# A selective-scan block between two quantised layers: fills spread over slots 24 to 54, first column of B by its own DMA

## The chip, the cores and the metric

The kernel runs on one core of one Trainium2 chip. The metric is the device time of one execution in microseconds (us), lower is better. The kernel before takes 4778.97 us, the median of three runs (4774.72 to 4779.82).

## The reference

The input is x of shape (4, 2048, 512) in float32. Three residual layers follow one another:

```
x = x + 0.5 * ffn(layernorm(x))            # x and the weight put on a 6-bit grid in blocks of 32, 512x512 product, bias
x = x + mamba(layernorm(x))
x = x + 0.5 * ffn(layernorm(x))

mamba(x):                                  # D_INNER = 1024 channels, 16 states
    x_proj, z = split(rmsnorm(x) @ W_in)
    xc = silu(causal_conv4(x_proj))
    dt_raw, B, C = split(xc @ W_x)         # 1 + 16 + 16 columns
    dt = softplus(dt_raw * w_dt + b_dt);   A = -exp(A_log)
    h[t] = exp(dt[t] * A) * h[t-1] + dt[t] * B[t] * xc[t]      # for each channel and state
    y[t] = sum over states of h[t] * C[t]
    return ((y + xc * D) * silu(z)) @ W_out + x
```

## The kernel before

**Blocks, chunks, slots.** The 8192 tokens are cut into 16 blocks of 512 (`BT`), the four sequences in turn. A block has 8 chunks of 128 channels (`CH`), a chunk 16 states, taken as 8 pairs (`PAIRS`). One pair of one chunk is a slot: 64 slots a block, slot m is pair q = m % 8 of chunk k = m // 8. In a slot ScalarE (ACT) writes the decays exp(dt*A) of the next pair to PSUM (line 619), GpSimd (POOL) writes `bx` = u * B of the next pair (line 491), VectorE (DVE) scans 2 x 512 columns (line 1059) and multiplies by C (line 1036), and TensorE (PE) adds the products up in `ys` with an identity matrix (line 784). `bx` and the decays have two buffers, the products four (`PRODS`).

**Three stages at once.** While block b is scanned, the first stage prepares block b+1 and the last stage finishes block b-1. Every step of them has a slot, and each engine takes its steps in the order that `walk` and the engine's `slot` function write out; engines wait for one another by semaphores alone. An engine that waits holds up all that stands behind it.

- First stage, four tiles of 128 tokens, one every 7 slots (`PRE_STEP`), the first at slot offset `AHEAD`, -11, so 11 slots before its block: load x (offset 0), statistics on DVE (2), inverse root on POOL (3), normalise on ACT (4), largest value, bias and block scale (5), reciprocal on DVE (6), rounding on POOL (7), transpose (8), copy (9), product (10), residual and statistics on DVE (13), second norm's eight small POOL operations (14), normalise on ACT (15), transpose, copy (16, 17).
- Then 16 fills, products of `W_in` with the normalised tokens: eight x (one per chunk) and eight z, at the slots of `IN_SLOT`. x of even chunks and z of odd chunks go to the PSUM bank `xb`, the others to the bank of the first stage (`in_bank`). One slot after a fill ACT copies it out (four operations for an x, one for a z); three slots after an x DVE does the convolution (three operations). SiLU runs in batches (`SILU_SLOT`, `Z_SILU_SLOT`), each between two table loads of ACT. Eight small products make dt_raw, B and C (`PROJ_SLOT`); SyncE stores them to DRAM at slot 56 and loads them back, spread over all partitions, from slot 57 on, B pair by pair behind the last use of the pair.
- Last stage, four tiles, one every 8 slots (`POST_STEP`): output product in two halves (slots 3 and 4, and every 8 on), residual (7), inverse root (8), normalise (12), bias (13), rounding (15), transpose (16), product (17), residual `post_last` (19), store.

**State between blocks.** The state that a sequence carries is folded into column 0 of B: `carry_in` on POOL multiplies the kept state by the first decay, scales B's column 0 by u's, adds them and writes column 0 of all 16 rows; ACT's `first_column` makes the first decay and then overwrites dt's column 0 with a large number, so that the scan forgets what stood before. For chunk 0 POOL first waits for all eight pairs of the new B and copies its column 0 aside (`first_b`, line 467).

**The gate.** In slots with q = 2 DVE adds xc * D to `ys` of the chunk before and multiplies by z (lines 1014, 1019). PE's sums of a new chunk (`SUMS`, pairs 0 and 1 in q = 3) wait for it, since `ys` is one bank. In a slot PE takes the sums first, then the first stage's parts, then the last stage's.

Functions that the steps below touch: `pre_part`, `carry_in`, `next_pair`, `first_column`, `next_decays`, `bank_read`, `add_pair` and the `slot` functions of PE, ACT and POOL.

## Time and profile before

| | before |
|---|---|
| median of 3 runs | 4778.97 us |
| profiled execution | 4778.5 us |
| its span | 4776.7 us |
| DVE busy | 4298.0 us (90%) |
| PE busy | 3991.7 us (84%) |
| POOL busy | 3521.1 us (74%) |
| ACT busy | 2855.6 us (60%) |
| mean granted TensorE clock | 0.924 of full |
| DMA, mean | 59 GB/s |

The span is the time from the first to the last instruction; 1.8 us of the profiled execution lie outside it. Busy shares are means over a start without scans (the first 210 us), sixteen blocks of some 285 us and an end of some 65 us. Where a wait is named, the view shows the engine that stood idle, the instruction that it could not start, and the event that came last before it started. An instruction that waits for several semaphores is put down to one of them.

### The profile page before, as it was taken

How to read it: one execution, taken by the hardware profiler on the slowest of the kernel's cores; microseconds unless marked ns; L12 is line 12 of the kernel's file. 1: busy time of each engine (PE TensorE's matmuls, PEld its weight loads, DVE VectorE, ACT ScalarE, POOL GpSimd, SP SyncE). 2: the span in 40 equal slices, each digit the busy share in tenths (PEclk: the TensorE clock that was granted, in tenths of full speed). 3: DMA queues.
4: the chain of work that ended last, by engine and by line, in shares of the span. 5: the costliest groups of instructions: out<-in, count | busy, mean ns of one | idle time of the engine just before them, and what ended most of it. 6: DMA issues, size and time to landing. Idle time of an engine off the chain costs nothing. (4 is left out here: it accounts for less than half of the span.)

```text
span 4776.7 us, 37547 instructions
## 1 busy us (share of the span) xinstructions
PE 3991.7 (84%) x9232; PEld 1700.7 (36%) x9232; DVE 4298.0 (90%) x3568; ACT 2855.6 (60%) x5589; POOL 3521.1 (74%) x3194
## 2 busy tenths in 40 slices
PE   4678797978989798897978989797897978879676
PEld 1233343433334243343434334343343433334232
DVE  3499999899999999989999998989999999999995
ACT  1466666656665666666656666666666666666552
POOL 2286968778686786968778686886868778696784
PEclk8889898989999899998989999898998989999898
DMA  2302012120121212012121211212012120211200
GB/s 57 111 24 98 25 42 91 38 100 27 59 72 42 95 31 100 27 40 91 40 98 31 79 48 47 91 36 98 29 36 96 40 93 31 92 39 40 78 18 13
DMA packets 123337, 279.79 MB, mean 59 GB/s; under 512 B 20576, under 2 KB 20576, under 8 KB 123120
## 3 DMA queue, kind: packets, MB, share of 16 engines
q1 hardware_dynamic: 123120, 277.41, 17.6%
q8 instruction: 74, 1.21, 0.1%
q14 instruction: 143, 1.17, 0.1%
HBM read 242.72 MB, written 34.64 MB: 58 GB/s over the span
## 5 line engine op out<-in xcount | busy, mean ns | idle before, releaser
L491 POOL TENSOR_TENSOR bx<-u,b_all 128x1024 f32<-128x1024 f32 x1024 | 2412.4, 2360 | 709.6 <-DVE hs L1059 684.1
L1059 DVE TENSOR_TENSOR_SCAN hs<-hs,bx 128x1024 f32<-128x1024 f32 x1024 | 2343.1, 2288 | 229.8 <-ACT hs L619 149.8
L784 PE MATMUL ys<-prod,ident 128*128 128x512 f32 x4096 | 2011.7, 632 | 535.7 <-DVE zs L1019 452.7
L784 PEld LDWEIGHTS ys<-prod,ident 128*128 128x128 f32 x4096 | 798.1, 201 | 1608.4 <-issue 951.7
L619 ACT ACTIVATE hs<-dt,neg_a 128x512 f32<-128x512 f32 x2048 | 1331.6, 682 | 33.1 <-ACT states L615 0.2
L1036 DVE TENSOR_TENSOR prod<-hs,c_all 128x1024 f32<-128x1024 f32 x1024 | 1246.5, 1217 | 15.2
L615 ACT ACTIVATE states<-hs 128x2 f32<-128x2 f32 x1022 | 173.8, 170 | 1116.7 <-DVE prod L1036 1113.1
L748 PE MATMUL post_bank<-w_out,zs 128*128 128x512 f32 x1024 | 461.9, 594 | 13.7 <-DVE post_x L921 11.3
L748 PE MATMUL xb<-xnT,w_in 128*128 128x512 f32 x1024 | 464.2, 596 | 5.4 <-ACT zs L682 4.1
L748 PE MATMUL pre_bank<-xnT,w_in 128*128 128x512 f32 x1024 | 460.9, 593 | 2.1 <-ACT zs L682 2.1
L748 PE MATMUL post_bank<-ffn_wT,post_qT 128*128 128x512 f32 x512 | 273.7, 685 | 106.5 <-ACT post_qT L575 106.5
L748 PEld LDWEIGHTS xb<-xnT,w_in 128*128 128x128 f32 x1024 | 193.6, 191 | 258.3 <-issue 247.6
L748 PEld LDWEIGHTS pre_bank<-xnT,w_in 128*128 128x128 f32 x1024 | 194.2, 190 | 248.8 <-issue 242.8
L748 PEld LDWEIGHTS post_bank<-w_out,zs 128*128 128x128 f32 x1024 | 189.7, 190 | 237.6 <-issue 215.6
L748 PE MATMUL pre_bank<-ffn_wT,pre_qT 128*128 128x512 f32 x512 | 242.8, 619 | 9.6 <-ACT xnT L661 5.9
L748 PEld LDWEIGHTS post_bank<-ffn_wT,post_qT 128*128 128x128 f32 x512 | 108.9, 219 | 264.4 <-ACT post_qT L575 141.8
L669 ACT ACTIVATE conv_in<-tails 128x3 f32<-128x3 f32 x128 | 25.9, 203 | 242.5 <-PE xb L748 127.6
L748 PEld LDWEIGHTS pre_bank<-ffn_wT,pre_qT 128*128 128x128 f32 x512 | 100.6, 199 | 141.1 <-issue 114.6
L450 POOL TENSOR_TENSOR dt<-dt,dt_pos 128x512 f32<-128x512 f32 x112 | 142.2, 1270 | 0.0
L958 DVE SCALAR_TENSOR_TENSOR xb<-conv_in,conv_w,xb 128x512 f32<-128x512 f32 x128 | 94.8, 741 | 33.7 <-ACT xb L674 32.9
L958 DVE SCALAR_TENSOR_TENSOR pre_bank<-conv_in,conv_w,pre_bank 128x512 f32<-128x512 f32 x128 | 95.4, 745 | 26.1 <-ACT pre_bank L674 24.4
L682 ACT ACTIVATE zs<-pre_bank 128x512 f32<-128x512 f32 x64 | 37.5, 586 | 132.1 <-PE pre_bank L748 132.1
(120 smaller groups left out, 3524.8 us busy)
## 6 DMA issues: line engine op xcount, KB each, us to landing
w_in<-in_L_attn_W_in SPq DMA_DIRECT2D x256, 256.0 KB, 2.6
b_all<-params_d SPq DMA_DIRECT2D x128, 512.0 KB, 5.3
c_all<-params_d SPq DMA_DIRECT2D x128, 512.0 KB, 5.2
pre_x<-in_L_attn_x SPq DMA_DIRECT2D x64, 256.0 KB, 2.8
skip_d<-pre_l SPq DMA_DIRECT2D x64, 256.0 KB, 2.0
post_x<-skip_d SPq DMA_DIRECT2D x64, 256.0 KB, 2.7
out_dram<-post_x SPq DMA_DIRECT2D x64, 256.0 KB, 2.2
dt_raw<-params_d SPq DMA_DIRECT2D x16, 256.0 KB, 3.4
```

The source lines that it names most:

```text
L450: pool.tensor_tensor(dt[:, p, :], dt[:, p, :], dt_pos[:, :], ALU.add).then_inc(dt_ready, 1)
L491: pool.tensor_tensor(bx[:, (m + 1) % 2, :, :], u[:, k % 2, :].rearrange("p (o t) -> p o t", o=1).to_broadcast((P, 2, BT)), b_all[:, 2 * q: ...
L615: act.activation(states[:, (par + before) % B_SZ, 2 * pair:2 * pair + 2], hs[:, n % RING, :, BT - 1], ACT.Copy).then_inc(state_kept, 1)
L619: act.activation(hs[:, n % RING, h, :], dt[:, k % 2, :], ACT.Exp, scale=neg_a[:, k, 2 * q + h:2 * q + h + 1]).then_inc(decay_ready, 1)
L669: act.activation(conv_in[:, 0:DCONV - 1], tails[:, par, c, :], ACT.Copy).then_inc(tail_act, 1)
L682: act.activation(zs[par % 2][:, c, :], in_bank("z", c)[:, :], ACT.Copy).then_inc(z_evacuated, 1)
L748: ins = pe.matmul(bank, lhsT(kk), rhs(kk), start=kk == 0, stop=kk == total - 1)
L784: ins = pe.matmul(ys[:, :], ident[:, :], prod[:, pair % PRODS, h, :], start=i + h == 0, stop=i + h == PAIRS)
L958: return dve.scalar_tensor_tensor(out=out, in0=conv_in[:, i:i + BT], scalar=conv_w[:, c, i:i + 1], in1=bank[:, :], op0=ALU.mult, op1=ALU.add)
L1036: dve.tensor_tensor(prod[:, m % PRODS, :, :], hs[:, m % RING, :, :], c_all[:, 2 * q:2 * q + 2, :], ALU.mult)\
L1059: dve.tensor_tensor_scan(hs[:, m % RING, :, :].rearrange("p h t -> p (h t)"), hs[:, m % RING, :, :].rearrange("p h t -> p (h t)"), bx[:, m ...
```

## The change

- `AHEAD` goes from -11 to -15: all steps of the first stage up to the last transpose come four slots earlier. The second weight load goes from slot 27 to 23.
- The 16 fills lie at 24 to 54 (22 slots before, 30 now). `in_bank` puts x and z of a chunk in the same bank, `xb` for even chunks; a z waits for the convolution of its own chunk, an x for the copy of the z before it in that bank.
- SiLU of xc at 37, 47, 53 (38, 47, 53 before); SiLU of z at 6, 11, 18 (8, 15, 21 before).
- Column 0 of B is stored by a DMA of its own ahead of the parameters, and loaded to all partitions behind dt_raw. In chunk 0 POOL writes column 0 pair by pair (`carry_into_pair`), each waiting for its own pair of B, instead of one write for all.
- ACT makes the first decay at q = 5 instead of 6 and overwrites dt's column 0 in a step of its own at q = 7 (`reset_column`).
- In slots with q = 3 PE takes its sums behind the parts of the first and last stage.
- `POST_STEP` is 8 before and after; the diff does not touch it.

```diff
-AHEAD = -11
+AHEAD = -15
-IN_SLOT = [28, 31, 34, 37, 40, 43, 46, 49, 29, 32, 35, 38, 41, 44, 47, 50]
+IN_SLOT = [24, 28, 31, 35, 38, 42, 45, 49, 29, 33, 36, 40, 43, 47, 50, 54]
-SILU_SLOT = [38, 38, 38, 47, 47, 47, 53, 53]
-Z_SILU_SLOT = [8, 8, 15, 15, 15, 21, 21, 21]
+SILU_SLOT = [37, 37, 37, 47, 47, 47, 53, 53]
+Z_SILU_SLOT = [6, 6, 6, 11, 11, 11, 18, 18]
-W_SLOT = (0, 27)
+W_SLOT = (0, 23)
...
-        def in_bank(kind, c):
-            return xb if (kind == "x") == (c % 2 == 0) else pre.bank
+        def in_bank(c):
+            return pre.bank if c % 2 else xb
...
+                    wait(sp, first_b_loaded, nb * 16)
+                        sp.dma_start(first_b_d, params[1:1 + NS, 0:1]).then_inc(first_b_stored, 16)
                     sp.dma_start(params_d, params).then_inc(params_stored, 16)
                     wait(sp, params_stored, (nb + 1) * 16)
                     wait(sp, softplus, (nb * CH - 1) * SP_STEPS + 2)
                     sp.dma_start(dt_raw[:, :], params_d[0:1, :].to_broadcast((P, BT))).then_inc(dt_raw_loaded, 16)
+                    wait(sp, first_b_stored, (nb + 1) * 16)
+                    wait(sp, first_b_scaled, nb * CH)
+                    sp.dma_start(first_b[:, :], first_b_d.rearrange("n o -> o n").to_broadcast((P, NS)))\
+                        .then_inc(first_b_loaded, 16)
...
-                if k == 0:
-                    for q in range(PAIRS):
-                        pool.wait_ge(b_loaded[q], (b + 1) * 16)
-                    wait(pool, state_in_b, g)
-                    pool.tensor_scalar(first_b[:, :], b_all[:, :, 0], 1.0, None, ALU.mult).then_inc(first_b_kept, 1)
...
-                pool.wait_ge(first_b_kept, b + 1)
+                pool.wait_ge(first_b_loaded, (b + 1) * 16)
...
-                wait(pool, bx_ready, g * PAIRS)
-                pool.tensor_tensor(b_all[:, :, 0], scaled_b[:, :], kept_state[:, :], ALU.add).then_inc(state_in_b, 1)
+                if k:
+                    wait(pool, bx_ready, g * PAIRS)
+                    pool.tensor_tensor(b_all[:, :, 0], scaled_b[:, :], kept_state[:, :], ALU.add)\
+                        .then_inc(state_in_b, 1)
+
+            def carry_into_pair(b, q):
+                pool.wait_ge(b_loaded[q], (b + 1) * 16)
+                pool.tensor_tensor(b_all[:, 2 * q:2 * q + 2, 0], scaled_b[:, 2 * q:2 * q + 2],
+                                   kept_state[:, 2 * q:2 * q + 2], ALU.add).then_inc(state_in_b, 1)
...
+            def reset_column(g):
+                k = g % CH
                 act.wait_ge(first_decay_ready, g + 1)
                 act.wait_ge(u_ready, g + 1)
                 act.activation(dt[:, k % 2, 0:1], reset[:, :], ACT.Copy).then_inc(reset_set, 1)
...
                 if pre_on and m == SLOTS - 1:
-                    first_column((b + 1) * CH)
+                    reset_column((b + 1) * CH)
+                if scan and k < CH - 1 and q == PAIRS - 1:
+                    reset_column(b * CH + k + 1)
...
-                    if q == 6:
+                    if q == 5:
                         first_column(b * CH + k + 1)
+                if pre_on and m == SLOTS - 2:
+                    first_column((b + 1) * CH)
...
-                if kind == "x":
-                    wait(pe, z_evacuated, nb * CH + c)
-                elif kind == "z" and c:
-                    wait(pe, conv_dve, (nb * CH + c) * CONV_STEPS)
+                if kind == "x" and c != 1:
+                    wait(pe, z_evacuated, nb * CH + max(c - 1, 0))
+                elif kind == "x":
+                    pe.wait_ge(xnT_ready, (nb + 1) * TILES)
                 elif kind == "z":
-                    pe.wait_ge(xnT_ready, (nb + 1) * TILES)
+                    pe.wait_ge(conv_dve, (nb * CH + c + 1) * CONV_STEPS)
...
-                for pair in (k * PAIRS + i for i in SUMS[q]):
-                    if (scan if pair >= 0 else post_on):
-                        add_pair(b, pair)
+                def sums():
+                    for pair in (k * PAIRS + i for i in SUMS[q]):
+                        if (scan if pair >= 0 else post_on):
+                            add_pair(b, pair)
+                if q != GATE + 1:
+                    sums()
                 for part in pre_parts(b, par, m, pre_on, ahead_on):
                     pre_part(*part)
                 if post_on:
                     post_part(b - 1, (par - 1) % B_SZ, m)
+                if q == GATE + 1:
+                    sums()
```

## Rows read from the trace of the kernel before

**Rows 1.** The page: busy time, share of the span and instructions of each engine.

```profile
PE 3991.7 (84%) x9232; PEld 1700.7 (36%) x9232; DVE 4298.0 (90%) x3568; ACT 2855.6 (60%) x5589; POOL 3521.1 (74%) x3194
```

**Rows 2.** Two blocks: length; PE, PEld, DVE, ACT, POOL busy; clock; DMA, GB/s.

```profile
477.40:762.30 284.90, 247.88 (x576) 106.15 (x576) 266.30 (x222) 177.75 (x349) 219.62 (x198) 0.92 0.18 60
1618.60:1902.30 283.70, 245.94 (x576) 105.49 (x576) 266.41 (x223) 178.11 (x349) 219.85 (x200) 0.93 0.18 60
```

**Rows 3.** DVE's waits in the block from 1618.5: total us, times, longest us.

```profile
DVE hs L1059 <- ACT hs L619: 9.7, 6, 2.7
DVE hs L1059 <- POOL bx L491: 4.3, 3, 2.3
DVE ys L1014 <- PE ys L784: 2.0, 1, 2.0
```

**Rows 4.** Timeline, slots 17-19: start, us, engine, line, operation, [idle <-releaser].

```profile
1693.24 1.05 POOL L442 TENSOR_TENSOR pre_q<-pre_l,pre_rs 128x512 fp8e4<-128x512 f32 x1
1694.18 1.30 ACT L619 ACTIVATE hs<-dt,neg_a 128x512 f32<-128x512 f32 x2
...
1698.08 4.68 POOL L491 TENSOR_TENSOR bx<-u,b_all 128x1024 f32<-128x1024 f32 x2
...
1700.55 2.30 DVE L1059 TENSOR_TENSOR_SCAN hs<-hs,bx 128x1024 f32<-128x1024 f32 x1 [1.91 <-ACT hs L619]
```

**Rows 5.** Table by stretch, as before: slots 27 to 41, same block.

```profile
1735.40:1806.10 70.70, 70.70 (x174) 31.83 (x172) 62.48 (x52) 41.59 (x87) 47.66 (x37) 1.00 0.15 45
```

**Rows 6.** Timeline, slots 28 to 31: the fill of x0 and ACT behind it.

```profile
1744.04 3.60 PE L748 MATMUL xb<-xnT,w_in 128*128 128x512 f32 x8
...
1747.68 0.20 ACT L669 ACTIVATE conv_in<-tails 128x3 f32<-128x3 f32 x1 [4.03 <-PE xb L748]
...
1749.33 1.30 ACT L619 ACTIVATE hs<-dt,neg_a 128x512 f32<-128x512 f32 x2
```

**Rows 7.** Timeline: scan 49.

```profile
1839.50 2.30 DVE L1059 TENSOR_TENSOR_SCAN hs<-hs,bx 128x1024 f32<-128x1024 f32 x1 [2.13 <-ACT hs L619]
```

**Rows 8.** DVE's groups by line: count, busy us, mean ns, idle us before.

```profile
L1036 DVE TENSOR_TENSOR prod<-hs,c_all 128x1024 f32<-128x1024 f32 x1024 | 1246.5, 1217 | 15.2
```

**Rows 9.** Timeline, slot 19: `post_last` and the output product behind it.

```profile
1702.76 0.67 DVE L921 SCALAR_TENSOR_TENSOR post_x<-post_bank,post_x 128x512 f32<-128x512 f32 x1
...
1703.49 3.70 PE L748 MATMUL post_bank<-w_out,zs 128*128 128x512 f32 x8 [0.68 <-DVE post_x L921]
```

**Rows 10.** Timeline at a block's turn: POOL's carry of chunk 0, and scan 0.

```profile
1898.52 0.27 POOL L467 TENSOR_SCALAR first_b<-b_all 128x16 f32<-128x16 f32 x1 [4.86 <-DMA b_all<-params_d]
...
1899.81 2.35 POOL L491 TENSOR_TENSOR bx<-u,b_all 128x1024 f32<-128x1024 f32 x1
...
1902.26 2.30 DVE L1059 TENSOR_TENSOR_SCAN hs<-hs,bx 128x1024 f32<-128x1024 f32 x1 [1.65 <-POOL bx L491]
```

**Rows 11.** The page's DMA issues: count, KB each, median us to landing.

```profile
pre_x<-in_L_attn_x SPq DMA_DIRECT2D x64, 256.0 KB, 2.8
```

**Rows 12.** POOL's groups by line.

```profile
L450 POOL TENSOR_TENSOR dt<-dt,dt_pos 128x512 f32<-128x512 f32 x112 | 142.2, 1270 | 0.0
```

**Rows 13.** Timeline, slots 38 to 40: a SiLU batch on ACT, and scan 40.

```profile
1792.59 1.28 ACT L687 ACT_TABLE_LOAD   x1
...
1793.88 1.67 ACT L687 ACTIVATE xc_shared<-xc_shared 128x512 f32<-128x512 f32 x3
...
1798.40 2.30 DVE L1059 TENSOR_TENSOR_SCAN hs<-hs,bx 128x1024 f32<-128x1024 f32 x1 [2.71 <-ACT hs L619]
```

**Rows 14.** Timeline ahead of scan 0: u, POOL's copy of column 0.

```profile
188.63 0.69 DVE L980 TENSOR_TENSOR u<-dt,xc_shared 128x512 f32<-128x512 f32 x1
...
206.57 0.27 POOL L467 TENSOR_SCALAR first_b<-b_all 128x16 f32<-128x16 f32 x1 [21.40 <-DMA b_all<-params_d]
...
210.26 2.30 DVE L1059 TENSOR_TENSOR_SCAN hs<-hs,bx 128x1024 f32<-128x1024 f32 x1 [10.63 <-POOL bx L491]
```

**Rows 15.** Timeline, slot 3: PE's first sums of a block.

```profile
1631.50 5.15 PE L784 MATMUL ys<-prod,ident 128*128 128x512 f32 x8 [13.16 <-DVE zs L1019]
```

More of the change, by code:

```diff
@@ L243, in build @@
         state_decayed = sem("state_decayed")
-        first_b_kept = sem("first_b_kept")
+        first_b_stored = sem("first_b_stored")
+        first_b_loaded = sem("first_b_loaded")
         state_in_b = sem("state_in_b")
@@ L355, in pre_part @@
                         wait(sp, b_loaded[q], nb * 16)
+                    wait(sp, first_b_loaded, nb * 16)
+                    with nc.allow_non_contiguous_dma(reason="one column of sixteen rows"):
+                        sp.dma_start(first_b_d, params[1:1 + NS, 0:1]).then_inc(first_b_stored, 16)
                     sp.dma_start(params_d, params).then_inc(params_stored, 16)
@@ L462, in carry_in @@
                 u0 = u[:, k % 2, 0:1]
-                if k == 0:
-                    for q in range(PAIRS):
-                        pool.wait_ge(b_loaded[q], (b + 1) * 16)
-                    wait(pool, state_in_b, g)
-                    pool.tensor_scalar(first_b[:, :], b_all[:, :, 0], 1.0, None, ALU.mult).then_inc(first_b_kept, 1)
                 pool.wait_ge(first_decay_ready, g + 1)
                 wait(pool, state_kept, (b - B_SZ) * SLOTS + (k + 1) * PAIRS)
-                wait(pool, state_in_b, g)
+                wait(pool, state_in_b, g + b * (PAIRS - 1) + (PAIRS - 1 if k else 0))
                 pool.tensor_tensor(kept_state[:, :], first_decay[:, :], states[:, b % B_SZ, k * NS:(k + 1) * NS],
@@ L485, in next_pair @@
                 n2 = b * SLOTS + m + 1
+                g = b * CH + (m + 1) // PAIRS
                 if q == 0:
-                    carry_in(b * CH + (m + 1) // PAIRS)
-                    pool.wait_ge(first_u_set, b * CH + (m + 1) // PAIRS + 1)
-                    pool.wait_ge(state_in_b, b * CH + (m + 1) // PAIRS + 1)
+                    carry_in(g)
+                    pool.wait_ge(first_u_set, g + 1)
+                if k == 0:
+                    carry_into_pair(g // CH, q)
+                if k == 0 or q == 0:
+                    pool.wait_ge(state_in_b, g + 1 + g // CH * (PAIRS - 1) + (PAIRS - 1 if k else q))
                 wait(pool, scanned, n2 - 1)
@@ L642, in pre_part @@
                     wait(act, params_stored, nb * 16)
+                    wait(act, first_b_stored, nb * 16)
                     evacuate(pre, nb * TILES + j)
@@ L664, in pre_part @@
                 for c in range(CH):
-                    g, bank = nb * CH + c, in_bank("x", c)
+                    g, bank = nb * CH + c, in_bank(c)
                     if m == IN_SLOT[c] + 1:
@@ L681, in pre_part @@
                         wait(act, out_proj, (nb - 1) * TILES)
-                        act.activation(zs[par % 2][:, c, :], in_bank("z", c)[:, :], ACT.Copy).then_inc(z_evacuated, 1)
+                        act.activation(zs[par % 2][:, c, :], in_bank(c)[:, :], ACT.Copy).then_inc(z_evacuated, 1)
                 if m in SILU_SLOT:
@@ L768, in bank_read @@
                     if i == 0:
-                        wait(pe, conv_dve, nb * CH * CONV_STEPS)
+                        wait(pe, z_evacuated, nb * CH)
                     else:
@@ L806, in pre_part @@
                         pe.wait_ge(xnT_ready, (nb + 1) * TILES)
-                        products(in_bank(kind, c)[:, :], lambda kk: w_in[f % 2][:, kk, :], lambda kk: xnT[:, kk, :], KM,
+                        products(in_bank(c)[:, :], lambda kk: w_in[f % 2][:, kk, :], lambda kk: xnT[:, kk, :], KM,
                                  0, 1, in_proj)
@@ L954, in pre_steps @@
                     base = (nb * CH + c) * CONV_STEPS
-                    y, bank = xc(par, c), in_bank("x", c)
+                    y, bank = xc(par, c), in_bank(c)
                     def tap(i, out):
```

1 line of the change is left out of this document (added).

## The prediction

> **What bounds the kernel now.** I read the engines' busy shares first: VectorE (DVE) is busy for 90% of the span, and no other engine is above 84% [rows 1]. Then a table by stretch: a block from scan 0 to the next block's scan 0 lasts about 285 us, of which DVE works 266.3 and 266.4, so it stands still for 18.6 and 17.3 us [rows 2]. The change adds and removes no DVE instruction, so its worth per block is the change in those idle microseconds. The waits of one block [rows 3] put them down as 9.7 to ScalarE (ACT), 4.3 to GpSimd (POOL) and 2.0 to TensorE (PE): 16.0. The rest of the 17.3 is gaps too small for the view.
>
> The labels need care. Scan 19 is put down to ACT (1.91 us), but its two decays ran from 1694.18 to 1695.48; the scan starts when the first of two `bx` that begin together at 1698.08 is done, half of 4.68 later, at 1700.42. POOL was late by a burst of small work, 1693.24 to 1698.08, 4.84 us [rows 4]. So POOL's true share is 4.3 + 1.9 = 6.2. Between slots 27 and 41, PE is busy for all 70.70 us and DVE for 62.48: 8.2 us of idle DVE [rows 5]. ACT waits there 4.03 us for the fill of x0 [rows 6], and the decays queue behind that. The last piece is 2.13 us behind a SiLU batch at scan 49 [rows 7]. 6.2 + 8.2 + 2.1 is 16.5, near the 16.0 above. An empty slot (scan 2.3 [rows 4], product 1.22 [rows 8]) is 3.5 us; I add 0.5 to 0.7 for a side operation of 512 columns (0.67 alone, [rows 9]), 1.4 for a residual with its moments or a gate, 2.2 for a convolution.
>
> **Part 1, column 0 of B.** At a block's turn POOL waits 4.86 us for the last pair of B to land before it copies column 0, and scan 0 then waits, here 1.65 us [rows 10]; the longest in the block of rows 3 is 2.3. The change lets pair 0 wait for its own load alone, and the column comes by DMA from slot 56, seven slots early. What is late next: nothing in POOL's chain for scan 0, since u and the decay exist before scan 63 ends. Added on POOL: one copy less and seven more writes of a pair's column, about a quarter microsecond each (four such operations between 1898.79 and 1899.81, [rows 10]), in slots 0 to 6. On SyncE two issues stand ahead of the loads of B; these have from slot 57 to 63, so I cost them at nothing. The x load of tile 1 is now queued behind them and behind the store of the parameters in slot 56, and is read in slot 58. Two slots with their gate last over 7 us, the load itself 2.8 [rows 11], so the margin is small: 0 to 2.8 us a block, and I take 0, since it still goes ahead of the loads of B.
>
> **Part 2, the first stage four slots earlier.** POOL's burst of 4.84 us (quantising one tile, second norm of the one before) moves from slots 3, 10 and 17 to 63, 6 and 13; the second norm of the last tile from 24 to 20. Everything else of POOL stays: the dt sum in q 4 (1.27, [rows 12]), u in q 5 and the bias of a tile (both of the same shape, taken alike), the carry before q 0 (1.02), `bx` 2.35 in each slot. So the bursts now fall on other work:
> - Slots 4 to 7: four `bx` 9.4, dt, u and bias 3.8, block scale 0.3, burst 4.8, carry 1.0, three column writes 0.7: 20.0. DVE's own work there is 4 x 3.5 and about 3.1 of side operations: 17.1. POOL is ahead by half a microsecond at most, so scan 8 waits 2.4.
> - Slot 13: u 1.3, burst 4.8 and the second stage's bias and scale 1.6 meet. From the start of scan 12, POOL: `bx` 13 ends at 1.7, dt 3.0, `bx` 14 (scan 12 must be done) 5.3, u 6.6, burst 11.4, bias and scale 13.0, `bx` 15 15.4. DVE: 4.8, 4.0 and 3.6, so scan 15 is due at 12.4 and waits 3.0.
> - Slot 63, from the start of scan 62: u 3.0, the carry 3.8, `bx` 0 6.2, burst 11.0, a column write, `bx` 1 13.7. DVE: 5.4, 3.5, 3.5, so scan 1 is due at 12.4: 1.3 to 1.4.
> Sum 6.8 a block, against 6.2 now (scan 19 and scan 26 are freed, as slots 17 and 24 lose their bursts). Bounds: 4 (DVE's side work covers one of the three) to 9.
>
> **Part 3, fills spread over 24 to 54.** In slots 27 to 40 there are now eight fills instead of nine. A fill is 3.43 us from start to start of its neighbours (1744.04, next matmuls at 1747.48: printed as 3.60, [rows 6]). PE stays without a gap from slot 27 to about 38, since the second stage's four output products and products of tile 2 still fall there, but it ends 3.4 us sooner. I follow the chain fill, ACT's copy (for an x, with the decays behind it, 1747.68 to 1750.63, 3.0 [rows 6], taken as 3.3 with the semaphores on either side; 0.6 for a z), ACT's next decays, scan, in microseconds from scan 24. PE: `post_last` of slot 27 at 15.4, output product 18.9, two sums 22.4, a sum 24.1, x1 27.5, output product 31.0, a sum 32.7, z0 36.1, two sums 39.6, x2 43.0 and so on to z2 at 65.7. Decays behind x1 30.8 (scan 31 due at 29.6: waits 1.2), behind z0 38.5 (scan 32 due 37.5: 1.0), behind x2 46.3 (scan 34 due 45.5: 0.8), behind z2 and the SiLU batch now in slot 37, 72.1 (scan 39 due 70.5: 1.6). Product 28 waits 0.4 for its sum. Sum 5.0, against 8.2. Bounds 0 (PE catches up) to 8.2 (it does not).
>
> **Part 4, SiLU moved.** The batch is a table load of 1.28, three SiLU in 1.67 and a load like the first, 4.3 us in all; scan 40 waits 2.71 behind it [rows 13]. The batch at 47 no longer shares its slot with the copy of x6, and slot 48 has a convolution (2.2 us of DVE): the 2.13 us at scan 49 go to 0. The last batch (53) now has a tile's normalising behind it (0.8): 0.6 at slots 54 and 55. The z batches at 6, 11 and 18 lie in slots whose successors carry DVE side work: 0.
> The rows show the first SiLU 1.29 us after its table load begins. The Trainium skill (ScalarE: Activation LUTs, What ACT_TABLE_LOAD costs) gives about 2.66 us for each switch, load and drain together; an estimate from it makes a batch of three 7.0 us, scan 39 would wait 4.3 and scan 49 about 1, and the gain below would be gone. The trace has the switch at half that, so the sum goes by the rows.
>
> **Part 5, sums behind the parts where q is 3.** PE no longer sits on the gate's semaphore with a fill behind it. But at slots 19 and 27 the output product waits for `post_last` of the same slot (in the trace it starts 0.06 us after DVE's 0.67, [rows 9]), and the sums now queue behind it; the product of slot 20 needs the first of them. 3.43 and 1.72 after `post_last` is 1.4 us later than product 20 is due: 1.4. At slot 60 I take 0.5 (a first-stage product ahead of the sums). At slot 4 the delay of up to 2.5 lies in POOL's lateness at scan 8 and adds nothing. Bounds 0.5 to 8 (rival 3). Sum 1.9.
>
> **The sum per block.** After: 6.8 + 5.0 + 0.6 + 1.9 = 14.3. Before: 16.0 in the block of rows 3; by rows 2 the other block shown has 1.3 more, so 16.7 as a mean. Gain 2.4 x 15 blocks = 36. Block 15 has no first stage and changes little.
>
> **Before the first scan.** POOL waits 21.40 us there for the eighth pair of B (206.57), and scan 0 starts at 210.26, though u was ready at 189.32 [rows 14]. With pair 0's wait alone, scan 0 can start near 194: 16 sooner. Late next: the x load of tile 2, now issued in slot 63 behind all B loads and read by DVE in slot 1; it lands about when the last pair does, near 205, so slot 2 starts near 207 instead of 217. Gain 10; bounds 4 to 17.
>
> Total 36 + 10 = 46. The profiled execution took 4778.5 us (span 4776.7, 1.8 outside it), the median is 4779.0; so 4733.
>
> **Rivals.**
> 1. PE catches up. Eight fills leave room, x1 is ready for scan 31, and 5.0 of part 3 fall away (the window's last DVE wait decides). For it: one fill in nine is gone and the gate no longer holds fills. Against: rows 5 have no gap at all. 15 x 5 = 75 less: 4658.
> 2. The change doesn't do what it says: the wait removed at scan 0 comes back as POOL's wait at scan 1, and the moved bursts and the sums cost what the fills save. That is 2.4 a block more than the forecast, and only the start's 10 stay: 4769, or up to 4783 if the start gains its 4 alone and the x load sticks out by half a microsecond. For it: POOL is the second wait in rows 3 and gets more crowded.
> 3. Slower: the sums behind the parts meet PE at its low clock. After 13.16 us of idleness PE took 5.15 us for eight sums, 1.7 more than the 3.43 of later ones [rows 15], and the first-stage products of slots 59 and 2 now come right ahead of the sums. The granted clock of such stretches lies between the two levels of 1.2 and 2.4 GHz. If three of the q 3 slots cost 2 us more each, part 5 is 8 instead of 1.9, 3.7 a block worse than now: 15 x 3.7 - 10 = 46 more: 4825. It decides from 3.1 us a block beyond part 5. The Trainium skill (TensorE: Matmul & The Clock Gate, What's actually happening) says that the clock follows how busy the array has been, at half rate when idle; rows 15 agree, and the reordering also fills some idle stretches.
>
> **How the numbers follow.** A measurement of this kernel tells 0.2% (9.6 us) from no change. Forecast 0.52, its own range 4695 to 4765; rival 1 0.19; rival 2 0.14; rival 3 0.15. Faster takes the forecast and rival 1 (0.71), same most of rival 2 (0.13), slower rival 3 with what is left of rival 2 (0.16). The range reaches to rival 1 and leaves out what rival 3 has beyond 4800: 4655 to 4800.
>
> **What will show it.** POOL's copy of column 0 and its wait for DMA are gone from the waits; scan 0 of block 0 near 194 and a DVE wait for an x load right after. Scans 1, 8 and 15 wait for `bx` about 1.4, 2.4 and 3.0; 19, 26 and 49 no longer wait; products 20 and 4 show PE's sums as releaser. DVE busy per block stays 266. If PE has gaps between slots 27 and 38, part 3 is wrong; if scans 8 and 15 are on time, part 2 is; a wait of DVE for x loads in every block breaks part 1.

## The result, and the profile after

The changed kernel takes 4835.5 us (median of 4 runs, 4833.9 to 4836.7) against 4778.1 for the kernel before it on the same chip: a ratio of 1.0121, with an interval of 1.0103 to 1.0138. It is slower by 57 us, outside the range that was given. The profiled execution took 4836.7 us, of which 4834.8 are the span.

The page's busy times, and the table by stretch for two blocks and for the fills of slots 27 to 37 (length; PE, PEld, DVE, ACT, POOL busy; clock; DMA share, GB/s), which answer to [rows 1, 2, 5]:

```profile
PE 4088.1 (85%) x9232; PEld 1726.9 (36%) x9232; DVE 4304.1 (89%) x3568; ACT 2844.0 (59%) x5589; POOL 3535.0 (73%) x3290
```

```profile
752.10:1040.50 288.40, 250.34 (x578) 106.34 (x576) 266.88 (x224) 177.22 (x349) 220.69 (x206) 0.94 0.18 60
1620.83:1912.75 291.92, 256.28 (x578) 108.34 (x576) 266.81 (x223) 177.33 (x349) 220.62 (x206) 0.91 0.18 59
1748.50:1802.00 53.50, 53.50 (x121) 23.77 (x122) 46.45 (x39) 24.82 (x54) 35.58 (x28) 0.94 0.12 40
```

DVE has as much work per block as before (266.8 instead of 266.3 to 266.4); the two blocks are 3.5 and 8.2 us longer than those of [rows 2], and 290.1 instead of 285.3 as a mean over blocks 2 to 13, because it stands still longer. PE is busy 96 us longer with the same 9232 matmuls, so some of them ran slower. DVE's waits in the second of these blocks, which answer to [rows 3] (total us, times, longest us):

```profile
DVE prod L1067 <- PE ys L809: 7.6, 3, 3.9
DVE hs L1090 <- ACT hs L635: 5.5, 4, 2.6
DVE prod L1067 <- issue: 4.0, 1, 4.0
DVE hs L1090 <- POOL bx L507: 2.7, 3, 1.2
DVE ys L1045 <- PE ys L809: 1.9, 1, 1.9
DVE post_rs L938 <- POOL post_s L440: 1.3, 1, 1.3
DVE pre_stats L942 <- DMA pre_x<-in_L_attn_x: 0.3, 1, 0.3
```

The products, which did not wait at all in the block of [rows 3], now wait for the sums: 7.6, and 4.0 more under the label "issue" (product 4: below, its sums start 1.97 us ahead of it, as those of product 20 do 1.98 ahead, so PE released it too). Over the whole run the idle time ahead of the products rose from 15.2 us [rows 8] to 164.8. These 149.6 us are more than the 58.1 by which the span grew, so part of them took the place of other waits:

```profile
L1067 DVE TENSOR_TENSOR prod<-hs,c_all 128x1024 f32<-128x1024 f32 x1024 | 1245.0, 1216 | 164.8 <-PE ys L809 95.5
```

The timeline of three of these waits, slots 2 to 4, 19 to 20 and 27 (start, us, engine, line, operation, [idle <-releaser]), beside [rows 9]:

```profile
1633.00 6.49 PE L773 MATMUL pre_bank<-ffn_wT,pre_qT 128*128 128x512 f32 x8 [4.00 <-ACT xnT L682]
...
1639.32 3.60 PE L773 MATMUL post_bank<-w_out,zs 128*128 128x512 f32 x8
...
1642.76 2.74 PE L809 MATMUL ys<-prod,ident 128*128 128x512 f32 x6
...
1644.73 1.23 DVE L1067 TENSOR_TENSOR prod<-hs,c_all 128x1024 f32<-128x1024 f32 x1 [3.96 <-issue]
...
1712.13 0.68 DVE L952 SCALAR_TENSOR_TENSOR post_x<-post_bank,post_x 128x512 f32<-128x512 f32 x1
...
1712.86 5.40 PE L773 MATMUL post_bank<-w_out,zs 128*128 128x512 f32 x8 [2.65 <-DVE post_x L952]
...
1718.10 4.03 PE L809 MATMUL ys<-prod,ident 128*128 128x512 f32 x9
...
1720.08 1.23 DVE L1067 TENSOR_TENSOR prod<-hs,c_all 128x1024 f32<-128x1024 f32 x1 [3.13 <-PE ys L809]
...
1748.50 6.76 PE L773 MATMUL post_bank<-w_out,zs 128*128 128x512 f32 x8 [2.99 <-DVE post_x L952]
```

In slot 2 a first-stage product, and in slots 19 and 27 an output product, stands between an idle PE and the sums, and each takes 5.4 to 6.8 us instead of the 3.60 to 3.70 of the same form elsewhere. The granted clock over the first two (seventh figure of the table by stretch, as a share of 2.4 GHz) is 0.57 and 0.68, so part of each ran at the lower level, 1.2 GHz:

```profile
1633.00:1639.49 6.49, 6.49 (x9) 2.88 (x10) 6.46 (x5) 4.16 (x8) 4.30 (x4) 0.57 0.00 0
1712.86:1718.26 5.40, 5.40 (x9) 2.38 (x10) 4.05 (x4) 2.82 (x6) 4.91 (x11) 0.68 0.27 98
```

In the kernel before, the first sums of the chunk ran in the gap that is now idle ahead of slot 19's output product (PE's timeline, ahead of [rows 9]):

```profile
1697.57 3.70 PE L784 MATMUL ys<-prod,ident 128*128 128x512 f32 x8 [0.24 <-DVE zs L1019]
```

The start, in DVE's timeline, which answers to [rows 14]:

```profile
194.68 2.30 DVE L1090 TENSOR_TENSOR_SCAN hs<-hs,bx 128x1024 f32<-128x1024 f32 x1 [1.78 <-POOL bx L507]
...
202.11 2.30 DVE L1090 TENSOR_TENSOR_SCAN hs<-hs,bx 128x1024 f32<-128x1024 f32 x1 [3.87 <-POOL bx L507]
204.91 0.69 DVE L942 BATCH_NORM_STATS2 pre_stats<-pre_x 128x6 f32<-128x512 f32 x1 [0.50 <-DMA pre_x<-in_L_attn_x]
```

The table sets DVE's waits beside the forecast, in us per block: means over blocks 2 to 13, from the idle time ahead of each DVE instruction in the traces. The last column is the experiment sums_between (below), the changed kernel with the last stage's parts behind the sums again.

| DVE waits at | before | forecast | changed | sums_between |
|---|---|---|---|---|
| scan 0 (column 0 of B) | 2.4 | 0 | 0 | 0 |
| scans 1, 8, 14 and 15 after; 15, 19, 26 before (POOL) | 3.9 | 6.8 | 3.9 | 6.4 |
| gate 18 | 0 | 0 | 1.6 | 1.8 |
| slots 27 to 40 without product 28 (fills) | 8.6 | 4.6 | 5.5 | 5.7 |
| scans 49, 54, 55 (SiLU) | 2.1 | 0.6 | 0 | 0 |
| products 4, 12, 20, 28 (sums) | 0 | 2.3 | 10.1 | 0.1 |
| the rest (x load, small gaps) | 0.1 | 0 | 0.2 | 0.3 |
| sum | 17.2 | 14.3 | 21.4 | 14.3 |

### The profile page after: what moved, and what is told of

The parts are those of the page before. It is cut to its first block and busy times, and to the rows that moved or that the text cites. A ratio compares the mean times of both kernels' runs of the same rounds, so it can differ in the third digit from the quotient of the medians.

```text
span 4834.8 us, 37812 instructions
## 1 busy us (share of the span) xinstructions
PE 4088.1 (85%) x9232; PEld 1726.9 (36%) x9232; DVE 4304.1 (89%) x3568; ACT 2844.0 (59%) x5589; POOL 3535.0 (73%) x3290
## 3 DMA queue, kind: packets, MB, share of 16 engines
q8 instruction: 75, 1.23, 0.1%
## 5 line engine op out<-in xcount | busy, mean ns | idle before, releaser
L809 PE MATMUL ys<-prod,ident 128*128 128x512 f32 x4096 | 1903.9, 608 | 92.9 <-DVE prod L1067 57.5
L1067 DVE TENSOR_TENSOR prod<-hs,c_all 128x1024 f32<-128x1024 f32 x1024 | 1245.0, 1216 | 164.8 <-PE ys L809 95.5
L809 PEld LDWEIGHTS ys<-prod,ident 128*128 128x128 f32 x4096 | 767.4, 193 | 1069.2 <-issue 911.3
L773 PE MATMUL post_bank<-w_out,zs 128*128 128x512 f32 x1024 | 519.6, 656 | 95.7 <-DVE post_x L952 84.8
L773 PE MATMUL pre_bank<-ffn_wT,pre_qT 128*128 128x512 f32 x512 | 379.6, 910 | 228.0 <-ACT xnT L682 169.3
L773 PEld LDWEIGHTS post_bank<-w_out,zs 128*128 128x128 f32 x1024 | 212.5, 211 | 387.9 <-issue 263.2
L773 PEld LDWEIGHTS pre_bank<-ffn_wT,pre_qT 128*128 128x128 f32 x512 | 146.0, 299 | 448.6 <-ACT xnT L682 207.2
L773 PE MATMUL post_bank<-ffn_wT,post_qT 128*128 128x512 f32 x512 | 243.7, 620 | 69.9 <-ACT post_qT L591 69.9
L773 PEld LDWEIGHTS post_bank<-ffn_wT,post_qT 128*128 128x128 f32 x512 | 97.8, 197 | 209.3 <-issue 111.3
L767 PE MATMUL pre_bank<-ident,conv_in 128*128 128x128 f32 x256 | 50.6, 331 | 140.8 <-ACT pre_qT L591 133.4
L703 ACT ACTIVATE zs<-xb 128x512 f32<-128x512 f32 x64 | 37.9, 591 | 156.5 <-PE xb L773 156.5
```

The lines of the kernel that those rows point to most:

```text
L703: act.activation(zs[par % 2][:, c, :], in_bank(c)[:, :], ACT.Copy).then_inc(z_evacuated, 1)
L767: ins = pe.transpose(bank[:, kk * P:(kk + 1) * P], src[:, kk * P:(kk + 1) * P], ident[:, :])
L773: ins = pe.matmul(bank, lhsT(kk), rhs(kk), start=kk == 0, stop=kk == total - 1)
L809: ins = pe.matmul(ys[:, :], ident[:, :], prod[:, pair % PRODS, h, :], start=i + h == 0, stop=i + h == PAIRS)
L1067: dve.tensor_tensor(prod[:, m % PRODS, :, :], hs[:, m % RING, :, :], c_all[:, 2 * q:2 * q + 2, :], ALU.mult)\
```

## The experiments

**The order of the sums.** Three kernels take part 5 alone. sums_first is the changed kernel with all sums ahead of all parts again:

```diff
-                if q != GATE + 1:
-                    sums()
+                sums()
                 for part in pre_parts(b, par, m, pre_on, ahead_on):
                     pre_part(*part)
                 if post_on:
                     post_part(b - 1, (par - 1) % B_SZ, m)
-                if q == GATE + 1:
-                    sums()
```

> The changed kernel with one part undone: PE takes the sums first in every slot, also where q is 3. Theory (the sums queued behind output products are the loss): the waits of products 4, 12, 20 and 28 and of the gate at slot 18, 11.8 us a block in the changed kernel, go; POOL's wait at scan 8, which they cover now, comes back with about 2.4; 9.4 less in 14 or 15 blocks gives 4695 to 4705 us. Rival (the sums behind the gate hold the fills, which is why they were moved): scans 36 to 40 wait 3.5 us a block more, and the time is 4745 or above.

Measured: 4737.0 us, 0.9917 of the kernel before (0.9901 to 0.9934). 98 us came back, so the order is where they went; but the time is 32 us above the range. The products' waits went, and scan 8 waits 2.04 us for POOL again (0.05 in the changed kernel, where product 4's wait covered it), near the 2.4 that was expected. But the expectation let gate 18's wait go too, and it stays at 1.85: it is no matter of this order. Over 14 blocks that is 26 of the 32 us; 0.6 a block more came at slot 14 (2.02 instead of 1.46).

sums_between puts the sums behind the first stage's parts and ahead of the last stage's:

```diff
                 for part in pre_parts(b, par, m, pre_on, ahead_on):
                     pre_part(*part)
-                if post_on:
-                    post_part(b - 1, (par - 1) % B_SZ, m)
                 if q == GATE + 1:
                     sums()
+                if post_on:
+                    post_part(b - 1, (par - 1) % B_SZ, m)
```

> The changed kernel with the sums of q 3 behind the first stage's parts, but ahead of the last stage's. Theory: in slots 3, 11, 19 and 27 no part of the first stage stands, so it is as with the sums first there: products 4, 20 and 28 do not wait; slots 35 and 43 keep the fills ahead. 4690 to 4705 us, equal to sums first within 10 us. Rival (the fills ahead of the gate matter): 20 us or more below sums first.

Measured: 4735.0 us, 0.9909 (0.9895 to 0.9924), level with sums_first as expected, though 30 us above the expected range, as sums_first was, for gate 18's wait is here too (1.78). So the loss comes from putting the sums behind the last stage's parts, and not behind the first stage's. At slots 19 and 27 those parts wait for DVE's `post_last`; at slot 3 the output product queues behind the slow first-stage product of slot 2. That product is slow here too, 5.5 us as a mean over blocks 2 to 13, but with the sums ahead of the output product, product 4 waits only 0.06.

before_sums_behind is the kernel before with only the new order in the slots where q is 3 (the diff of the change for these lines).

> The kernel before with this part of the change alone: in slots with q 3 PE takes the sums behind the parts. Theory: products 20 and 28 wait 2 to 3 us each, product 4 less, as no product of the first stage stands in slot 2 here: 5 to 8 us a block, 4850 to 4890 us. Rival (the loss needs the first stage's new slots): within 10 us of the kernel before.

Measured: 4877.5 us, 1.0208 (1.0193 to 1.0223). The order costs 98.5 us there too, with the first stage and the fills where they were. So the loss doesn't need the other parts. Product 20 waits 3.76 and product 28 2.25 as means over the blocks; the output product of slot 19 takes 5.2 us as a mean, and in one block PE stood idle for 4.82 and 0.36 us around the transposes ahead of it; that of slot 27 takes 3.70. So product 28's wait is there without a slow output product.

**Column 0 of B.** column_alone is the kernel before with part 1: the column's own DMA, the carry pair by pair, without ScalarE's split of its first-column step.

> The kernel before with column 0 of B by its own DMA and pair by pair, nothing else moved. Theory: the first scan starts near 195 instead of 210 us and keeps what it gains, as no x load is read in slot 1; scan 0 of a block no longer waits (2.3 us): 4778 - 15 - 35 = 4728 us. Rival (the wait moves to scan 1 or 2, since POOL is then behind with its other work): the start alone, 4763 us.

Measured: 4739.5 us, 0.9923 (0.9908 to 0.9938), between the theory's 4728 and the rival's 4763, nearer to the theory. No scan 0 in the blocks waits any more, as forecast; blocks last 283.3 us. What the theory had wrong is the start: scan 0 of block 0 begins at 205.1, not near 195, because DVE takes the moments of an x tile just ahead of it and waits for that load (DVE's timeline; this execution is 4.7 above the median):

```profile
204.24 0.69 DVE L928 BATCH_NORM_STATS2 pre_stats<-pre_x 128x6 f32<-128x512 f32 x1 [10.21 <-DMA pre_x<-in_L_attn_x]
```

**Order or clock.** kept_busy leaves the order as the change has it and gives PE matmuls whose results nobody reads, ahead of the products that ran at the low clock:

```diff
+            def keep_busy(n):
+                for _ in range(n):
+                    pe.matmul(xb[:, 0:P], ident[:, :], ffn_wT[:, 0, 0:P], start=True, stop=True)
...
+                    if kind == "ffn":
+                        keep_busy(16)
                     bank_read(nb, fill)
...
                         elif part == 0:
+                            if j == 2:
+                                keep_busy(8)
                             pe.wait_ge(post_last, t - 1)
```

> The changed kernel, with matmuls of 128 columns into the bank xb, which nothing uses then: 16 ahead of each first-stage product (slots 59, 2, 9, 16) and 8 ahead of the output product of slot 19. Their results are never read. The order of the sums is left as the change has it. Theory: what the sums cost behind the parts is half order, half TensorE's low clock (first-stage product 6.49 and 6.21 us, output product of slot 19 5.40 us, against 3.43 to 3.60 when PE did not stand still before). With PE at work ahead of them these go to about 3.5; the wait of product 20 falls from 3.13 to about 1.4 us, that of product 4 from 3.68 to about 1, that of gate 18 from 1.64 to near 0; product 28 (no such matmuls ahead of it) stays at 2.2 to 2.8; about 2 us come back as scan 8's wait for POOL. Net 4 us a block: 4765 to 4790. Rival: the order alone is the cost and the clock has no part in it: the waits stay and the time with them, 4825 to 4845.

Measured: 4770.0 us (7 runs), 0.9974 (0.9963 to 0.9986). The timeline of slots 19 and 20 of kept_busy, and the granted clock over the output product:

```profile
1695.18 1.95 PE L784 MATMUL xb<-ffn_wT,ident 128*128 128x128 f32 x16
...
1697.27 0.68 DVE L961 SCALAR_TENSOR_TENSOR post_x<-post_bank,post_x 128x512 f32<-128x512 f32 x1
...
1698.00 3.70 PE L773 MATMUL post_bank<-w_out,zs 128*128 128x512 f32 x8 [0.87 <-DVE post_x L961]
...
1703.52 1.23 DVE L1076 TENSOR_TENSOR prod<-hs,c_all 128x1024 f32<-128x1024 f32 x1 [1.44 <-PE ys L814]
```

```profile
1698.00:1701.70 3.70, 3.70 (x9) 1.79 (x10) 3.67 (x4) 2.82 (x6) 3.37 (x5) 1.00 0.33 102
```

With PE at work up to 0.87 us before it, the output product takes 3.70 us at the full clock, and product 20 waits 1.44, where the prediction had 1.4 from the order alone; 3.13 - 1.44 = 1.7 is the clock's share. Product 4 goes from 3.68 to 1.84, gate 18 from 1.64 to 0.32, and product 28, which was expected to stay at 2.2 to 2.8, from 2.79 to 1.04, as its output product now also has a shorter idle time ahead of it. The four products wait 4.3 us a block instead of 10.1: 4.3 is left for the order, 5.8 goes with the low clock. Work without any use made the kernel 65 us faster than the change left it.

evac_early_only gets at the same idle time without extra work: ScalarE's copy of the first stage's second transposes one slot earlier.

```diff
-    AHEAD + i for i in (0, 2, 3, 4, 8, 9, 10, 13, 14, 15, 16, 16, 17))
+    AHEAD + i for i in (0, 2, 3, 4, 8, 9, 10, 13, 14, 15, 16, 16, 16))
```

> The changed kernel (4835) with one edit: ScalarE's copy of the first stage's second transposes stands in the slot of the transposes, one slot earlier. The sums stay behind the parts. No matmul is added, so this is kept_busy without its extra work: PE idles 4.0 us less ahead of the first-stage products of slots 59, 2, 9 and 16, and they start up to 4 us earlier. Theory: the first-stage product of slot 2 is done before the output product of slot 3 has to start, at 3.5 to 5 us instead of 6.49; product 4's wait goes from 3.68 to 0.5 to 2 us and gate 18's from 1.64 to near 0; product 20 keeps 3.1, because PE idles as before ahead of the output product of slot 19 and still takes 5.4 us for it; product 28 keeps 2.2 to 2.8; scan 8's wait for POOL comes back with up to 2. Net 2 to 4 us a block, 4775 to 4805. Rival: PE idle, now elsewhere, costs the same: the waits of products 4 and 20 together stay above 6 us, 4825 to 4840.

Measured: 4788.8 us (9 runs), 1.0021 (1.0010 to 1.0031), in the theory's range. Product 4 fell to 0.61 and gate 18 to nothing. But the first-stage product of slot 2 did not get faster: PE had stood still 4.94 us ahead of the transposes and 1.23 more, and the product took as long as before, only from an earlier start (PE's timeline):

```profile
1613.51 1.12 PE L767 MATMUL pre_bank<-ident,conv_in 128*128 128x128 f32 x4 [4.94 <-ACT pre_qT L591]
1615.86 6.64 PE L773 MATMUL pre_bank<-ffn_wT,pre_qT 128*128 128x512 f32 x8 [1.23 <-ACT xnT L682]
```

Product 20 waits 3.72 and product 28 2.15. So the earlier start freed product 4 while the low clock stayed, against the theory, which had this product at 3.5 to 5 us; where nothing starts earlier, as at products 20 and 28, nothing was won over the two. At slot 16 sums now stand between the transposes and the product: in one block four of them took 3.62 us where four take 1.88 elsewhere, and the product behind them 3.72; its mean over blocks 2 to 13 falls from 6.0 to 3.8, and gate 18 is free.

**The first stage and the fills.** first_stage_alone is column_alone with `AHEAD = -15` instead of -11 and nothing else.

> column_alone (4739: the kernel before with column 0 of B by its own DMA) with the first stage four slots earlier and nothing else: fills, SiLU batches and the order of the sums as before the change. Theory: parts 3 and 4 of the change do save what was forecast, and part 2 eats it: the waits at scans 1, 8, 14, 15 and gate 18 (8.3 us in sums_between) come, those at scans 15, 19 and 26 (3.9) go, the window of the fills keeps its 11.3. That is 4.4 us a block more than column_alone: 4790 to 4815. Rival: the first stage costs nothing where it is put (what its bursts add at scans 1, 8 and 15 they free at 19, 26 and at the x0 fill of slot 28, which no longer waits for the last transposes), and parts 3 and 4 save nothing either: 4725 to 4755.

Measured: 4829.2 us, 1.0103 (1.0088 to 1.0118): 90 us slower than column_alone, 14 above the theory's range and far from the rival. DVE's waits in one block of column_alone, and of first_stage_alone:

```profile
DVE hs L1076 <- ACT hs L635: 11.2, 7, 2.7
DVE ys L1031 <- PE ys L801: 2.0, 1, 2.0
DVE hs L1076 <- POOL bx L507: 2.0, 2, 1.6
...
```

```profile
DVE hs L1076 <- ACT hs L635: 10.1, 6, 2.7
DVE hs L1076 <- POOL bx L507: 3.5, 3, 1.2
DVE ys L1031 <- PE ys L801: 3.0, 2, 2.0
DVE post_rs L924 <- POOL post_s L440: 2.0, 1, 2.0
DVE prod L1053 <- issue: 0.8, 1, 0.8
...
```

POOL's wait at the scale of slot 14 and the gate of slot 18 come in, and the waits for ACT hardly fall. Means over blocks 2 to 13: 20.3 us of waits against 15.3. Blocks 1 to 14 are 5.7 us longer each, 80 in all, of which these 5.0 are the most; the two blocks shown also differ by 0.9 us of DVE work (267.2 against 266.3), and why stays open. Block 0 is 12 us longer but begins 7.6 sooner, 5 net. That makes the 85 us by which the two profiled executions differ; column_alone's was the slowest of its four.

Together these kernels make a path from one kernel to the other, each step measured (ScalarE's split of its first-column step goes with the fills). The two steps in the middle were measured in this order alone; in another order their sizes may differ:

| step | us after it | difference |
|---|---|---|
| the kernel before | 4779 | |
| column 0 of B by its own DMA (column_alone) | 4739 | -39 |
| first stage four slots earlier (first_stage_alone) | 4829 | +90 |
| fills, banks, SiLU batches (sums_first) | 4737 | -92 |
| sums behind the parts (the change) | 4835 | +98 |

late_first_stage is sums_between with the first stage's move undone and the spread fills kept, in slots 28 to 55:

```diff
-AHEAD = -15
+AHEAD = -11
-IN_SLOT = [24, 28, 31, 35, 38, 42, 45, 49, 29, 33, 36, 40, 43, 47, 50, 54]
+IN_SLOT = [28, 31, 35, 38, 41, 44, 47, 50, 33, 36, 39, 42, 45, 48, 51, 55]
-SILU_SLOT = [37, 37, 37, 47, 47, 47, 53, 53]
+SILU_SLOT = [40, 40, 40, 48, 48, 48, 54, 54]
-PROJ_SLOT = [45, 46, 46, 48, 49, 50, 54, 54]
-W_SLOT = (0, 23)
+PROJ_SLOT = [45, 46, 46, 49, 50, 51, 55, 55]
+W_SLOT = (0, 27)
```

> sums_between with part 2 undone: the first stage where the kernel before has it (4 slots later), the fills from 28 to 55 in the banks of their own x (8 instead of 9 in slots 28 to 41), SiLU batches at 40, 48 and 54. Theory: POOL's bursts fall on slots 3, 10, 17 and 24 again, so the waits at scans 1, 8, 14 and 15 and at gate 18 (1.2, 2.0, 3.2, 1.8) give way to those of the kernel with the column alone (scan 15 0.4, 19 1.9, 26 1.6): 4.3 us a block less; the fills, one fewer in the window, wait as in sums_between or less (5 us, with scan 39 gone 3). 4 to 7 us a block below sums_between: 4630 to 4675. Rival: with the fills squeezed into four slots less PE is as full as in the kernel before (11.3 us of waits between 31 and 49 there), and both halves cancel: 4725 to 4745.

Measured: 4825.9 us, 1.0092 (1.0077 to 1.0107): neither. POOL's waits did go (0.6 us a block are left), but scan 50 now waits 6.89 us, because ScalarE waits 5.57 us for a late fill and then runs the SiLU batch of slot 48, and the last first-stage tile of slot 20 meets the last stage there (product 20 2.85, slot 23 3.6). It tells that POOL's bursts were not the only thing that the slots decide, and settles nothing more.

**The SiLU batch, and a kernel that beats both.** In the changed kernel scan 39 waits 2.57 us because ScalarE waits 3.74 us for the fill of z2 and then runs the batch of slot 37. silu_40 is sums_between with `SILU_SLOT` beginning 40, 40, 40.

> The changed kernel with the sums between the first stage's parts and the last stage's, as in sums_between (4735), and the first SiLU batch in slot 40 instead of 37. Theory: scan 39 waits 2.57 us because ScalarE in slot 37 first waits for the fill of z2 (3.74 us in the changed kernel) and then runs the batch of 4.3 us ahead of the next decays; three slots later the fills have caught up, and slot 41 has a convolution as cover. The wait goes, at most 0.5 us comes back at scan 42: 31 to 38 us less, 4697 to 4705. Rival: PE's lateness stays the bound up to slot 41 and the wait only changes its scan (40 to 42): 4725 to 4737.

Measured: 4739.0 us, 0.9912 (0.9897 to 0.9927), no gain. Scan 39's wait went, and product 44 waited 3.45 instead (timeline of ACT, PE and DVE):

```profile
1784.17 1.28 ACT L708 ACT_TABLE_LOAD   x1
1785.47 1.67 ACT L708 ACTIVATE xc_shared<-xc_shared 128x512 f32<-128x512 f32 x3
1787.15 1.28 ACT L709 ACT_TABLE_LOAD   x1
...
1791.78 0.58 ACT L591 ACTIVATE post_qT<-post_bank 128x512 f32<-128x512 f32 x1
```

```profile
1792.41 3.70 PE L773 MATMUL post_bank<-ffn_wT,post_qT 128*128 128x512 f32 x8 [2.23 <-ACT post_qT L591]
...
1802.81 2.74 PE L809 MATMUL ys<-prod,ident 128*128 128x512 f32 x6
```

```profile
1804.80 1.22 DVE L1067 TENSOR_TENSOR prod<-hs,c_all 128x1024 f32<-128x1024 f32 x1 [3.45 <-PE ys L809]
```

The batch holds up the copy that the last stage's product waits for, PE stands still 2.23 us with two fills queued behind that product, and the sums of slot 43 come after them all.

silu_40_kept_busy adds the 16 matmuls ahead of each first-stage product to it.

> silu_40 with 16 matmuls of 128 columns into the unused bank xb ahead of each first-stage product. Theory: in sums_between the gate of slot 18 waits 1.78 us because the first-stage product of slot 16 takes 6.23 us after 4.01 us of idle PE and the last stage's transposes and sums queue behind it. At 3.5 us the wait is gone: 1.8 us a block, 27 us less than silu_40. Rival: what gate 18 waits for is POOL's lateness at scan 15 (1.18 us and the rs before it 2.0), which stays: within 5 us of silu_40.

Measured: 4730.5 us, 0.9893 (0.9878 to 0.9908), 8.6 less than silu_40 and between the two. Gate 18 fell from 1.22 to 0.20, so the low clock of the first-stage product was its cause; but product 44 took 0.5 of it back, and the first scan is 4.6 us later, perhaps since the extra matmuls also stand in the start; that is not shown.

silu_42_evac_early is sums_between with the batch at 42 and the earlier copy of evac_early_only.

> sums_between (4735) with two edits: the first SiLU batch in slot 42 instead of 37, and ScalarE's copy of the first stage's second transposes one slot earlier, in the slot of the transposes themselves. Theory: in silu_40 the batch stood ahead of the copy of the last stage's last transposes (slot 41), the product behind it and the fills came late, and product 44 waited 3.45 us in place of scan 39's 2.57. In slot 42 that copy is done. And the first-stage product of slot 16 waits 4.01 us for a copy that ScalarE holds back behind the next decays though it stands idle for 3.8 us before; with the copy in its earlier place the product runs at once, at 3.5 instead of 6.2 us, and gate 18's 1.8 goes, as the extra matmuls did it in silu_40_kept_busy (0.20), without their price at the start. 2.6 + 1.7 less up to 1.5 that may come back at 43 to 45: 2.8 to 4.3 a block, 4670 to 4693. Rival: PE is still late at slot 44 whatever stands before it; the wait at product 44 stays at 2.5 or more and only gate 18 gains: 4705 to 4720.

Measured: 4674.6 us, 0.9781 (0.9766 to 0.9795), as the theory had it. Scan 39 and gate 18 don't wait, product 44 waits 0.95. The product of slot 16, which took 6.21 us after 4.01 of idle PE in the changed kernel, follows at once in PE's timeline:

```profile
1370.39 1.88 PE L809 MATMUL ys<-prod,ident 128*128 128x512 f32 x4
1372.11 3.60 PE L773 MATMUL pre_bank<-ffn_wT,pre_qT 128*128 128x512 f32 x8
```

quantise_early is silu_42_evac_early with the first half of the first stage one slot further ahead:

```diff
-AHEAD = -15
+AHEAD = -16
-    AHEAD + i for i in (0, 2, 3, 4, 8, 9, 10, 13, 14, 15, 16, 16, 16))
+    AHEAD + i for i in (0, 2, 3, 4, 9, 10, 11, 14, 15, 16, 17, 17, 17))
```

> silu_42_evac_early with the first half of the first stage (load of x, moments, normalising, quantising) one slot earlier still, the second half where it is: POOL's quantising (2.1 us) and second norm (2.7 us), which fall into the same slot 63, 6 and 13 in the changed kernel, now fall into neighbouring ones. Theory: it is their coincidence that makes scans 1, 14 and 15 late (1.24, 2.0, 1.2); scan 1 goes to 0.5 or less and 14 and 15 together to 1 to 2; scan 8 stays near 2.0, since both still lie between slots 4 and 7. 1.9 to 3 us a block below silu_42_evac_early, 28 to 45 us. Rival: POOL's whole work between two carries decides, not its place: within 10 us of silu_42_evac_early.

Measured: 4635.8 us (4634.3 to 4636.1), 0.9698 of the kernel before (0.9682 to 0.9714): faster than both kernels. DVE's waits in one of its blocks:

```profile
DVE hs L1090 <- ACT hs L635: 3.3, 4, 1.2
DVE post_rs L938 <- POOL post_s L440: 1.6, 1, 1.6
DVE hs L1090 <- POOL bx L507: 1.5, 3, 1.2
DVE prod L1067 <- PE ys L809: 1.0, 1, 1.0
...
```

The sum of the expectation held, its places only in part: scan 1's 1.24 went, but scan 8 fell from 2.0 to 0.7 where no change was expected, and the waits of slots 14 and 15 together only went from 3.2 to 2.8, where 1 to 2 was expected. So the coincidence of quantising and second norm made scan 1 late, and at slots 14 and 15 it is the smaller part. That scan 8 gained too, though both still lie ahead of it, the theory does not explain, and it stays open.

## Why the prediction was wrong

- **Part 5 is the step that failed.** It had 1.4 at product 20, 0.5 at slot 60, nothing at slot 4, 1.9 in sum, and the chance of 0.15 on the case that it is 8 (rival 3). Measured by the table: products 4, 12, 20 and 28 wait 10.1 us a block, and beside sums_between the whole is 21.4 - 14.3 = 7.1 net. Rival 3's price and its 4825 are near the measured 4835. The step "3.43 and 1.72 after `post_last`" took the output product at the full clock from a row where PE had stood still 0.68 us ahead of it [rows 9]. But sums moved behind `post_last` leave PE nothing to do while it waits, 2.65 us at slot 19, and the product takes 5.40. The order as such was priced right at product 20 alone, 1.44 with PE kept busy. At product 4, which it had at nothing, 1.84 is left then, and at product 28, for which part 3 had 0.4, 1.04: 4.3 in all against 2.3. The other 5.8 of the 10.1 are the low clock, for which the sum had no term. The change itself took away the work that had kept the clock up.
- **Rival 3 had the mechanism and only half of the place.** It named the first-stage products of slots 59 and 2. At product 4 that is so (6.49 us at a clock of 0.57); at products 20 and 28 it is the last stage's output product (5.40 and 6.76 us). Its 6.1 for the clock is near the 5.8 that went with it in kept_busy. That its 4825 comes so near is in part luck: the order cost 2 us more than it took, and 3.0 of the 10.1 covered waits elsewhere. The idle stretches that the reordering was said to fill became longer, 2.65 at slot 19 instead of 0.68. The Trainium skill (TensorE: Matmul & The Clock Gate, What's actually happening) has the array throttled by default and released by activity, which rows 15 had already supported; the runs agree, as kept_busy wins 65 us with added activity alone.
- **Rival 2** had the right place for a part: scan 1 waits 1.24 for POOL where scan 0 waited before. But without part 5's loss the kernel takes 4735, not 4769 or more, so the rest did not cost what it saved.
- **The cover at slot 4** was said to be up to 2.5 us of POOL's lateness at scan 8. There is cover, 2.0 (scan 8 waits 0.05 instead of 2.04), but product 4's wait is 3.7.
- **Part 2.** Scans 1, 8 and slots 14 and 15 have 1.24, 1.97 and 3.2 with the sums out of the way, against 1.3 to 1.4, 2.4 and 3.0: three sizes right to about 0.4. What was left out is gate 18, 1.8 us, again a first-stage product at the low clock (6.21 us after 4.01 of idle PE) with transposes and sums behind it. As a step by itself the move costs 90 us, of which the prediction had (6.8 - 3.9) x 15 = 44.
- **Part 3.** PE has no gap from 1748.50 to 1802.00, the window of slots 27 to 37, and the scans there still wait in sums_between (5.7 with slot 27), so rival 1 falls. Scans 31, 32, 34 wait 1.20, 1.19 and 0.58 against 1.2, 1.0 and 0.8; scan 39 2.57 against 1.6.
- **Part 4.** Scan 49 no longer waits, as forecast, and the 0.6 at 54 and 55 did not appear. The Trainium skill's price of about 2.66 us for a table switch (ScalarE: Activation LUTs, What ACT_TABLE_LOAD costs) makes, by an estimate from it, the first SiLU start that long after its load began. In silu_40 it starts 1.30 after, as in [rows 13]; the measurement decides.
- **Part 1.** Scan 0 begins at 194.7 (forecast near 194) and waits in no later block. The x load of tile 1 sticks out 0.16 a block, between 0 and 2.8. After scan 0 it is not the x load that DVE waits for (0.50) but POOL's `bx` of scan 1 (3.87). The block after starts at 462.4 instead of 477.4: 15 gained where 10 was taken, within 4 to 17.
- **The sum.** Without part 5's loss the waits are sums_between's 14.3, the forecast's own figure, and its time 4735 beside 4733. That is in part luck: gate 18's 1.8 and scan 39's extra 1.0 were missing from the forecast, and the 2.3 at the products stood in their place.

## What to carry to other kernels

An order on an engine's queue is priced by what the engine does while it waits, not by the wait alone: work moved behind a semaphore leaves an idle stretch, and the next matmuls are to be costed from rows that follow such a stretch. Extra work ahead of them is one remedy (4770), an earlier start another (4789); leaving the order as it was is the better one here (4735). A duration read where the engine had been busy is the low end of the range there, not its middle. A wait that disappears should be followed to the next queue: here it moved from scan 39 to product 44, and came under another wait at scan 8.

## What the runs showed of the hardware that was not expected

Idle stretches of nearly the same length were followed by different clocks: after 2.65 us the output product of slot 19 took 5.40 us (clock 0.68), after 2.82 us a product of the same shape in silu_42_evac_early took 3.70 (PE's timeline):

```profile
1380.68 3.70 PE L773 MATMUL post_bank<-ffn_wT,post_qT 128*128 128x512 f32 x8 [2.82 <-ACT post_qT L591]
```

So the length of the last stretch alone doesn't tell the clock. In the changed kernel's slot 19 the granted clock was still 1.00 in the idle stretch itself and fell only during the product; ahead of slot 2's product it was 0.50 already while PE stood still (table by stretch of the changed kernel):

```profile
1710.25:1712.80 2.55, 0.00 (x0) 0.00 (x0) 2.55 (x4) 2.50 (x4) 1.09 (x1) 1.00 0.00 0
1629.05:1632.95 3.90, 0.00 (x0) 0.00 (x0) 3.87 (x4) 3.05 (x8) 3.55 (x6) 0.50 0.00 0
```
